# Attention and feed-forward on eight cores: 64-row and one-column matmuls all sent to the first tile of the array

## The chip, the cores and the metric

The kernel runs on all eight cores of one Trainium2 chip. Every core runs the same program on its own data. The metric is the device time in microseconds of the slowest core; lower is better.

The engines are named here as in the profile: PE is TensorE (PEld its weight loads), ACT is ScalarE, DVE is VectorE, POOL is GpSimd, and SP is SyncE, which here issues transfers only.

## What is computed

One layer with the norm behind each part: latent attention with a rotary part, then a gated feed-forward with int8 weights. The input is 2 sequences of 8192 tokens of 2048 values; there are 16 heads.

```python
q = rmsnorm(x @ wq_a.T) @ wq_b.T            # 16 heads x (128 plain + 64 rotary)
kv = x @ wkv_a.T                            # 512 latent + 64 rotary, shared by the heads
kv_x = rmsnorm(kv[..., :512]) @ wkv_b.T     # 16 heads x (128 key + 128 value)
qf = concat([q_nope, rope(q_pe)]); kf = concat([k_nope, rope(k_pe)])
attn = softmax(einsum('bqhd,bkhd->bhqk', qf, kf) / sqrt(192))
x = layernorm(x + einsum('bhqk,bkhd->bqhd', attn, v).reshape(b, s, 2048) @ wo.T)
x = layernorm(x + (silu(x @ w_gate * s_gate) * (x @ w_up * s_up)) @ w_down * s_down)
```

## The kernel before

Each core has 2048 query tokens (`T`) and all 8192 tokens (`S`) of their sequence as keys. Its stages follow one another with barriers between: queries (written to DRAM as `qfn` and `qfp`), the latent keys (kept in SBUF as `kv_c`, with the rotary key part `k_pe`), attention, the output projection with the first norm, and the feed-forward. Only attention is touched by the change.

Attention goes head by head, 16 of them. A head begins with its preparation. TensorE builds the keys `kf` (L769) and values `Vt` (L804) of the head from `kv_c`, and sums squares over the keys (L745 for the 128 plain rows, L747 for the 64 rotary rows) and over the queries (L830, L832). These sums come from matmuls with a column of ones as weights, so their output has one partition. VectorE takes maxima of them, and a bias for the exponential comes out of it (`bias`).

Then follows the loop over keys. `HF` is T // 2 = 1024, so a head has two halves of 1024 queries, and each half has 64 blocks of 128 keys. Such a block with its half is one item. `emit_scores(j)` makes the scores of an item in one of two PSUM tiles `scp` of 1024 columns: two matmuls of 512 columns over the 128 plain rows (L874) and two over the 64 rotary rows (L879, L883), then ScalarE's exponential of 128 x 1024 into `at_sb` (L900). `emit_av(j - 1)` follows in TensorE's order: two matmuls of values by weights into `avp` (L916), and two with the column of ones into `lp`, the row sums of the softmax (L920, L924).

The rotary score matmuls are placed on two tiles of the array. The first reads partitions 0 to 63, the second 64 to 127; `k_pe` holds the same 64 rows twice (it is written twice in the stage before), and so does `qfp`. The row sum matmuls are placed on two tiles as well, by their output: the first writes partition 0 of `lp`, the second partition 32. The matmuls with the same shapes in the preparation (L745, L747, L830, L832) give no position.

After the last item of a half comes `emit_post`: on ScalarE the logarithm of the row sums (L940, L941), the exponential of its negative (L946), on TensorE the broadcast of the result over the partitions (L950), a copy to SBUF (L954), and VectorE's scaling of the half's output (L958). The scores of the first item of the second half stand before `emit_post` of the first half in the order of the program.

Transfers of the stage are issued on SyncE's queue by the helper `GDma.dma` (L65), which rotates over a fixed number of semaphores; `qld` has six. Queries of head h + 1 are loaded at the start of head h: `qfn` with one transfer, `qfp` with two, one for each half of the partitions. VectorE waits for them (`qld.wait`) before the sums over the queries.

Of the kernel before, what the change touches and what calls it, by code (L numbers as in the profile page):

```python
# [6 lines left out]
BF16 = mybir.dt.bfloat16  # L7
I8 = mybir.dt.int8
AF = mybir.ActivationFunctionType
# [3 lines left out]
P = 128  # L13
B = 2
S = 8192
T = 2048
# [5 lines left out]
DR = 64  # L22
# [56 lines left out]
def build_program():  # L79
    nc = bass.Bass("TRN2", target_bir_lowering=False)  # L80
    t = nc.tensor
    sc = nc.scalar
    v = nc.vector
    g = nc.gpsimd
    s = nc.sync
# [26 lines left out]
    d_qfp = nc.dram_tensor("qfp_sp", [T // P, DR, NH, P], BF16,  # L112
                           kind=SCRATCH_KIND).ap()
# [19 lines left out]
    NKS = S // P  # L133
# [4 lines left out]
    def alloc(*args):  # L138
        cm = nc.sbuf_tensor(*args)
        hnd = cm.__enter__()  # L140
        ctx_stack.append(cm)
        return hnd
# [14 lines left out]
    ones_bf = alloc("ones_bf", [P, 1], BF16)  # L157
# [13 lines left out]
    with (nc.sbuf_tensor("c_sd", [1, H], F32) as c_sd,  # L171
# [12 lines left out]
        for dst, src, n in ((sd_bc, c_sd, H),):  # L184
            for j in range(0, n, 512):
# [3 lines left out]
                                 start=True, stop=True))  # L189
# [7 lines left out]
    if BUILD_PHASES >= 2:  # L197
# [51 lines left out]
        for seg in range(3):  # L249
# [3 lines left out]
                             start=True, stop=True))  # L253
# [28 lines left out]
        for i in range(NQT):  # L282
# [6 lines left out]
            for seg in range(3):  # L289
# [3 lines left out]
                for kc in range(16):  # L293
                    mm = t.matmul(ql_ps[sg_i % 2][:], xT[bx][:, kc, :],
                                  wqa[:, kc, seg * 512:(seg + 1) * 512],
                                  start=(kc == 0), stop=(kc == 15))
# [85 lines left out]
        for h in range(NH):  # L382
# [9 lines left out]
            for win in range(T // 512):  # L392
# [3 lines left out]
                for kc in range(12):  # L396
                    mm = t.matmul(qn_ps[iw % 2][:],
                                  wqbn[h % 2][:, kc, :],
                                  q_lora[:, kc, win * 512:(win + 1) * 512],
                                  start=(kc == 0), stop=(kc == 11))  # L400
# [10 lines left out]
        for ts in range(NQT):  # L411
# [12 lines left out]
            for kc in range(12):  # L424
# [3 lines left out]
                              stop=(kc == 11))  # L428
# [20 lines left out]
            for h in range(NH):  # L449
                mm = t.transpose(trp_ps[:, h * P:(h + 1) * P],  # L450
                                 qptok[ts % 2][:, h * DR:(h + 1) * DR], ident[:])
# [18 lines left out]
    if BUILD_PHASES >= 1:  # L470
        _snap = nc.snapshot_sems()
        kv_c = alloc("kv_c", [P, 4, S], BF16)
        k_pe = alloc("k_pe", [P, S], BF16)
# [186 lines left out]
    if BUILD_PHASES >= 3:  # L660
# [3 lines left out]
        HF = T // 2  # L664
        NCK = (HF + 511) // 512
        qfn = [alloc(f"qfn{i}", [P, T], BF16) for i in range(2)]
        qfp = [alloc(f"qfp{i}", [P, T], BF16) for i in range(2)]
        atb = alloc("at_sb", [P, 4, HF], BF16)
        sqb = [alloc(f"sqb{i}", [P, 512], BF16) for i in range(2)]
        sqp = [alloc(f"sqp{i}", [DR, 512], BF16) for i in range(2)]  # L670
# [35 lines left out]
        qld.dma(s, qfn[0][:], d_qfn[0])  # L706
        qld.dma(s, qfp[0].ap()[0:DR].rearrange("p (n f) -> p n f", f=P),
                d_qfp[:, :, 0, :].rearrange("n p f -> p n f"))
        qld.dma(s, qfp[0].ap()[DR:P].rearrange("p (n f) -> p n f", f=P),
                d_qfp[:, :, 0, :].rearrange("n p f -> p n f"))  # L710

        for h in range(NH):
            hb = h % 2
            if h + 1 < NH:
                if h >= 1:
                    _w(g, vvm, h * (S // 512))
                wlc.dma(g, wkvb[(h + 1) % 2][:], d_wkvb[h + 1])
                if h >= 1:
                    _w(s, scm, h * 2 * NKS)
                    _w(s, vsq, vsq.v)  # L720
                qld.dma(s, qfn[(h + 1) % 2][:], d_qfn[h + 1])
                qld.dma(s,
                        qfp[(h + 1) % 2].ap()[0:DR].rearrange(
                            "p (n f) -> p n f", f=P),
                        d_qfp[:, :, h + 1, :].rearrange("n p f -> p n f"))
                qld.dma(s,
                        qfp[(h + 1) % 2].ap()[DR:P].rearrange(
                            "p (n f) -> p n f", f=P),
                        d_qfp[:, :, h + 1, :].rearrange("n p f -> p n f"))

# [81 lines left out]
                    Vt[:, vg * 4:(vg + 1) * 4, :],  # L812
                    scp[vg % 2].ap()[:, 0:512].rearrange("p (sl f) -> p sl f", sl=4)))

            qld.wait(v, 3 * (h + 1))
            for qc in range(T // 512):
                if qc < 2:
                    _w(v, k2m)
# [46 lines left out]
            def emit_scores(j):  # L865
                qh, ks = items[j]
                q0 = qh * HF
                idx = h * 2 * NKS + j
                if idx >= 2:
                    _w(t, exd, idx - 1)  # L870
                if j < 2:
                    _w(t, vve)
                for o, wd in cks:
                    t.matmul(scp[idx % 2][:, o:o + wd],  # L874
                             kf[:, ks * P:(ks + 1) * P],
                             qfn[hb][:, q0 + o:q0 + o + wd],
                             start=True, stop=False)
                if HF == 1024:
                    t.matmul(scp[idx % 2][:, 0:512],  # L879
                             k_pe[0:DR, ks * P:(ks + 1) * P],  # L880
                             qfp[hb][0:DR, q0:q0 + 512],
                             start=False, stop=True, tile_position=(0, 0))
                    mm = t.matmul(scp[idx % 2][:, 512:1024],  # L883
                                  k_pe[DR:P, ks * P:(ks + 1) * P],
                                  qfp[hb][DR:P, q0 + 512:q0 + 1024],
                                  start=False, stop=True,
                                  tile_position=(DR, 0))
                else:
                    for o, wd in cks:
                        mm = t.matmul(scp[idx % 2][:, o:o + wd],  # L890
                                      k_pe[0:DR, ks * P:(ks + 1) * P],
                                      qfp[hb][0:DR, q0 + o:q0 + o + wd],
                                      start=False, stop=True)
                scm.inc(mm)
                _w(sc, scm)
                if j == 0:
                    _w(sc, bsd)
                if idx >= 4:
                    _w(sc, pat, idx - 3)
                exd.inc(sc.activation(atb[:, idx % 4, 0:HF],  # L900
                                      scp[idx % 2][:, 0:HF],
                                      AF.Exp, bias=bias[:, 0:1],
                                      scale=SCALE))

            def emit_av(j):
                qh, ks = items[j]
                idx = h * 2 * NKS + j
                ph = h * 2 + qh
                _w(t, exd, idx + 1)
                if ks == 0:  # L910
                    _w(t, bsd)
                    if ph >= 1:
                        _w(t, aod, ph)
                        _w(t, rbd, ph)
                for o, wd in cks:
                    t.matmul(avp[:, o:o + wd], Vt[:, ks, :],  # L916
                             atb[:, idx % 4, o:o + wd],
                             start=(ks == 0), stop=(ks == NKS - 1))
                if HF == 1024:
                    t.matmul(lp[0:1, 0:512], ones_bf[:],  # L920
                             atb[:, idx % 4, 0:512],
                             start=(ks == 0), stop=(ks == NKS - 1),
                             tile_position=(0, 0))
                    mm = t.matmul(lp[32:33, 512:1024], ones_bf[:],  # L924
                                  atb[:, idx % 4, 512:1024],
                                  start=(ks == 0), stop=(ks == NKS - 1),
                                  tile_position=(0, 32))
                else:
                    for o, wd in cks:
                        mm = t.matmul(lp[0:1, o:o + wd], ones_bf[:],  # L930
                                      atb[:, idx % 4, o:o + wd],
                                      start=(ks == 0), stop=(ks == NKS - 1))
                pat.inc(mm)

            def emit_post(qh):
                q0 = qh * HF
                ph = h * 2 + qh
                _w(sc, pat, (ph + 1) * NKS)
                if HF == 1024:
                    sc.activation(rl[:, 0:512], lp[0:1, 0:512], AF.Ln)  # L940
                    rcd.inc(sc.activation(rl[:, 512:1024], lp[32:33, 512:1024],  # L941
                                          AF.Ln))
                else:
                    rcd.inc(sc.activation(rl[:, 0:HF], lp[0:1, 0:HF], AF.Ln))
                _w(sc, rcd)
                rcd.inc(sc.activation(rl[:, 0:HF], rl[0:1, 0:HF], AF.Exp,  # L946
                                      scale=-1.0))
                _w(t, rcd)
                for o, wd in cks:
                    mm = t.matmul(lp[:, o:o + wd], onesr_f[:],  # L950
                                  rl[0:1, o:o + wd], start=True, stop=True)
                bcd.inc(mm)
                _w(sc, bcd)
                rbd.inc(sc.copy(rb[:], lp[:, 0:HF]))  # L954
                _w(v, rbd)
                if h >= 2 and qh == 0:
                    spl.wait(v, h - 1)
                aod.inc(v.scalar_tensor_tensor(aob[hb][:, q0:q0 + HF],  # L958
                                               avp[:, 0:HF], 1.0, rb[:, 0:HF],
                                               ALU.mult, ALU.mult))  # L960
# [420 lines left out]
```

How the kernel before makes its waits and increments, by code:

```python
def _w(eng, sem, val=None):  # L49
    eng.wait_ge(sem.h, sem.v if val is None else val)
# [9 lines left out]
    def dma(self, eng, dst, src):  # L60
        j = self.n % self.nslots
        prev = 16 * (self.n // self.nslots)
        if prev > 0:
            eng.wait_ge(self.s[j], prev)
        inst = eng.dma_start(dst, src).then_inc(self.s[j], 16)
        self.n += 1
        return inst
# [1 line left out]
    def wait(self, eng, k=None):  # L69
        k = self.n if k is None else k
        if k <= 0:
            return
        for j in range(self.nslots):
            cnt = (k - j + self.nslots - 1) // self.nslots
            if cnt > 0:
                eng.wait_ge(self.s[j], 16 * cnt)
# [2 lines left out]
def build_program():  # L79
# [252 lines left out]
                emit_qltr(i - 1)  # L332
        emit_qltr(NQT - 1)
        if "qlora" in d_tap:
            _w(s, qev)
            s.dma_start(d_tap["qlora"], q_lora[:]).then_inc(tap_sem.h, 16)
            tap_sem.v += 16
        xl.wait(s)
        s.wait_ge(wl.h, wl.v)
        s.wait_ge(wlg.h, wlg.v)
        s.wait_ge(tap_sem.h, tap_sem.v)
        nc.all_engine_barrier()
# [107 lines left out]
            _w(v, ptr)  # L453
            if ts >= 2:
                spp.wait(v, ts - 1)
            pev.inc(v.tensor_copy(qfpst[ts % 2][:], trp_ps[:]))
            _w(s, pev)
            spp.dma(s, d_qfp[ts],
                    qfpst[ts % 2].ap().rearrange("p (nh f) -> p nh f", nh=NH))
        spn.wait(s)
        spp.wait(s)
        s.wait_ge(wl.h, wl.v)
        tbl.wait(s)
        nc.all_engine_barrier()
        free_to(base)
```

## Time and profile before

| | us |
|---|---|
| median of 5 runs | 10204.18 |
| the runs | 9602.54 to 10442.61 |
| the profiled execution | 9604.36 |
| its span, slowest core | 9602.8 |
| TensorE busy in the span | 8392.6 |
| ScalarE busy | 3147.8 |
| VectorE busy | 1481.0 |

The table is read with some care. The profiled execution is one of its own, and it is near the shortest of the runs. The cores of the profile differ little: their spans are 9582.5 to 9602.8 us. Busy times overlap between engines, and a matmul's recorded duration overlaps that of the next one, so the distance between two starts tells what a matmul costs in a stream, and its duration does not.

### The profile page before, as it was taken

Reading aid. Unit: us, or ns where it says so; the run is one execution under the profiler, and the core shown is the slowest. Engines: PE = TensorE matmul, PEld = TensorE weight load, DVE = VectorE, ACT = ScalarE, POOL = GpSimd, SP = SyncE. Lnnn points to the kernel's source line nnn. Section 1 sums busy time; section 2 is a strip of 40 time slices with the busy share of each in tenths; the row PEclk is TensorE's granted clock in tenths of the full one; section 3 lists DMA queues with packets and bytes.
Section 4 is the critical chain, followed back from the end, with each engine's and each line's share of the span. In section 5 each row is a group of like instructions: output and inputs, shape, how many; then the busy total and the mean of one; then the engine's idle time right before and its main releaser. Section 6 shows DMA issues by size and latency. Waiting matters only on the chain. (4 is left out here: it accounts for less than half of the span.)

```text
span 9602.8 us, 115405 instructions; the slowest of 8 cores (9582.5 to 9602.8 us)
## 1 busy us (share of the span) xinstructions
PE 8392.6 (87%) x41904; PEld 3023.8 (31%) x41904; DVE 1481.0 (15%) x2732; ACT 3147.8 (33%) x3465; POOL 704.4 (7%) x1160
## 2 busy tenths in 40 slices
PE   7859899898998989989998988669979978988986
PEld 3326422222222222222222222234424433433432
DVE  2035410111001110111101110331011101111101
ACT  2205456454554546554564545011001000000000
POOL 0001000000000000000000000001221121122122
PEclk9979999999999999999999999789999999999998
DMA  4336200000000000000000001444565475466456
GB/s 62 79 72 104 46 8 1 8 8 8 7 2 8 8 8 7 2 8 8 8 1 8 7 3 24 139 138 150 179 213 173 150 230 182 149 196 211 149 181 205
DMA packets 329876, 757.58 MB, mean 79 GB/s; under 512 B 88323, under 2 KB 90371, under 8 KB 320773
## 3 DMA queue, kind: packets, MB, share of 16 engines
q0 software_dynamic: 235840, 609.59, 21.9%
q1 hardware_dynamic: 93510, 140.61, 4.9%
q8 instruction: 375, 6.14, 0.3%
q14 instruction: 151, 1.24, 0.0%
HBM read 491.41 MB, written 62.91 MB: 58 GB/s over the span
## 5 line engine op out<-in xcount | busy, mean ns | idle before, releaser
L900 ACT ACTIVATE at_sb<-scp,bias_sb 128x1024 bf16<-128x1024 f32 x2048 | 2278.5, 1113 | 1290.0 <-PE scp L883 1289.8
L916 PE MATMUL avp<-at_sb,V_sb 128*128 128x512 bf16 x4096 | 1262.2, 390 | 54.7 <-ACT at_sb L900 34.0
L874 PE MATMUL scp<-qfn,kf_sb 128*128 128x512 bf16 x4096 | 1276.0, 394 | 0.0
L1215 PE MATMUL e_d<-e_wd,e_fuse 128*128 128x512 bf16 x2048 | 802.5, 392 | 303.0 <-DMA e_wd<-wd 229.1
L1167 PE MATMUL e_g<-e_h1t,e_gw 128*128 128x512 bf16 x4096 | 936.0, 382 | 84.8 <-DVE e_fuse L1185 34.7
L1172 PE MATMUL e_u<-e_h1t,e_uw 128*128 128x512 bf16 x4096 | 925.8, 379 | 0.0
L883 PE MATMUL scp<-qfp,k_pe 64*128 64x512 bf16 x2048 | 809.9, 395 | 0.0
L879 PE MATMUL scp<-qfp,k_pe 64*128 64x512 bf16 x2048 | 809.7, 395 | 0.0
L1219 PE MATMUL e_d<-e_wd,e_fuse 128*128 128x512 bf16 x2048 | 801.9, 392 | 0.0
L924 PE MATMUL lp<-at_sb,ones_bf 128*1 128x512 bf16 x2048 | 781.1, 381 | 0.0
L920 PE MATMUL lp<-at_sb,ones_bf 128*1 128x512 bf16 x2048 | 781.0, 381 | 0.0
L1180 ACT ACTIVATE e_silu<-e_g,sg_sb 128x512 f32<-128x512 f32 x256 | 175.5, 687 | 1601.1 <-PE e_u L1172 1601.1
L958 DVE SCALAR_TENSOR_TENSOR aob<-avp,rb_sb 128x1024 bf16<-128x1024 f32 x32 | 39.2, 1225 | 3831.0 <-ACT rb_sb L954 3831.0
L1167 PEld LDWEIGHTS e_g<-e_h1t,e_gw 128*128 128x128 bf16 x4096 | 396.4, 98 | 594.0 <-issue 145.4
L1172 PEld LDWEIGHTS e_u<-e_h1t,e_uw 128*128 128x128 bf16 x4096 | 400.9, 98 | 483.2
L879 PEld LDWEIGHTS scp<-qfp,k_pe 64*128 64x128 bf16 x2048 | 189.7, 93 | 904.2 <-issue 904.2
L1261 ACT ACTIVATE e_sqj<-e_oc 128x2048 bf16<-128x2048 f32 x16 | 30.6, 1910 | 1312.4 <-DVE e_oc L1258 1312.4
L920 PEld LDWEIGHTS lp<-at_sb,ones_bf 128*1 128x1 bf16 x2048 | 162.2, 79 | 891.6 <-issue 891.6
L1185 DVE SCALAR_TENSOR_TENSOR e_fuse<-e_u,su_sb,e_silu 128x512 bf16<-128x512 f32 x256 | 191.9, 751 | 1621.8 <-ACT e_silu L1180 1621.8
L65 POOL DMA_DIRECT2D e_wd<-wd x512 | 362.4, 708 | 925.1 <-PE e_d L1219 907.5
L1215 PEld LDWEIGHTS e_d<-e_wd,e_fuse 128*128 128x128 bf16 x2048 | 204.1, 100 | 677.4 <-issue 491.4
L916 PEld LDWEIGHTS avp<-at_sb,V_sb 128*128 128x128 bf16 x4096 | 234.7, 97 | 535.4 <-issue 535.4
(155 smaller groups left out, 6276.1 us busy)
## 6 DMA issues: line engine op xcount, KB each, us to landing
e_wd<-wd POOLq DMA_DIRECT2D x512, 512.0 KB, 3.8
e_gw<-wg POOLq DMA_DIRECT2D x256, 512.0 KB, 3.5
e_uw<-wu POOLq DMA_DIRECT2D x256, 512.0 KB, 4.3
xw<-x_full POOLq DMA_DIRECT2D x64, 512.0 KB, 5.3
d_xo<-x_own SPq DMA_DIRECT2D x16, 1024.0 KB, 7.3
h_sp<-d_h1b SPq DMA_DIRECT2D x16, 1024.0 KB, 3.9
e_h1r<-h_sp SPq DMA_DIRECT2D x16, 1024.0 KB, 9.6
out<-e_ob SPq DMA_DIRECT2D x16, 1024.0 KB, 5.0
```

Source lines behind the costliest of these rows:

```text
L65: inst = eng.dma_start(dst, src).then_inc(self.s[j], 16)
L874: t.matmul(scp[idx % 2][:, o:o + wd], kf[:, ks * P:(ks + 1) * P], qfn[hb][:, q0 + o:q0 + o + wd], start=True, stop=False)
L879: t.matmul(scp[idx % 2][:, 0:512], k_pe[0:DR, ks * P:(ks + 1) * P], qfp[hb][0:DR, q0:q0 + 512], start=False, stop=True, tile_position=(0, 0))
L883: mm = t.matmul(scp[idx % 2][:, 512:1024], k_pe[DR:P, ks * P:(ks + 1) * P], qfp[hb][DR:P, q0 + 512:q0 + 1024], start=False, stop=True, til ...
L900: exd.inc(sc.activation(atb[:, idx % 4, 0:HF], scp[idx % 2][:, 0:HF], AF.Exp, bias=bias[:, 0:1], scale=SCALE))
L916: t.matmul(avp[:, o:o + wd], Vt[:, ks, :], atb[:, idx % 4, o:o + wd], start=(ks == 0), stop=(ks == NKS - 1))
L920: t.matmul(lp[0:1, 0:512], ones_bf[:], atb[:, idx % 4, 0:512], start=(ks == 0), stop=(ks == NKS - 1), tile_position=(0, 0))
L924: mm = t.matmul(lp[32:33, 512:1024], ones_bf[:], atb[:, idx % 4, 512:1024], start=(ks == 0), stop=(ks == NKS - 1), tile_position=(0, 32))
L1167: t.matmul(gup_ps[it % 2][:], gw[it % 2][:, kc, :], h1t[tt % 2][:, kc, :], start=(kc == 0), stop=(kc == 15))
L1172: mm = t.matmul(uup_ps[it % 2][:], uw[it % 2][:, kc, :], h1t[tt % 2][:, kc, :], start=(kc == 0), stop=(kc == 15))
L1215: t.matmul(dn_ps[j][:, 0:512], fuse[:, ic, tsl * P:(tsl + 1) * P], wdb[gli % 3][:, ici, 0:512], start=(ic == 0), stop=(ic == 63))
L1219: mm = t.matmul(dn_ps[j][:, 512:1024], fuse[:, ic, tsl * P:(tsl + 1) * P], wdb[gli % 3][:, ici, 512:1024], start=(ic == 0), stop=(ic == 63))
```

## The change

The tile `qfp` has 64 partitions instead of 128, and its second transfer per head goes. The wait for the loads counts two per head instead of three. In `emit_scores` both rotary matmuls read partitions 0 to 63 of `k_pe` and `qfp`, without a tile position. In `emit_av` both row sum matmuls write partition 0 of `lp`, without a tile position. `emit_post` takes one logarithm over 1024 columns of partition 0. The second copy of `k_pe` is still written in the stage before.

```diff
-        qfp = [alloc(f"qfp{i}", [P, T], BF16) for i in range(2)]
+        qfp = [alloc(f"qfp{i}", [DR, T], BF16) for i in range(2)]
...
-                qld.dma(s,
-                        qfp[(h + 1) % 2].ap()[DR:P].rearrange(
                             "p (n f) -> p n f", f=P),
                         d_qfp[:, :, h + 1, :].rearrange("n p f -> p n f"))
...
-            qld.wait(v, 3 * (h + 1))
+            qld.wait(v, 2 * (h + 1))
...
-                if HF == 1024:
-                    t.matmul(scp[idx % 2][:, 0:512],
-                             k_pe[0:DR, ks * P:(ks + 1) * P],
-                             qfp[hb][0:DR, q0:q0 + 512],
-                             start=False, stop=True, tile_position=(0, 0))
-                    mm = t.matmul(scp[idx % 2][:, 512:1024],
-                                  k_pe[DR:P, ks * P:(ks + 1) * P],
-                                  qfp[hb][DR:P, q0 + 512:q0 + 1024],
-                                  start=False, stop=True,
-                                  tile_position=(DR, 0))
-                else:
-                    for o, wd in cks:
-                        mm = t.matmul(scp[idx % 2][:, o:o + wd],
-                                      k_pe[0:DR, ks * P:(ks + 1) * P],
-                                      qfp[hb][0:DR, q0 + o:q0 + o + wd],
-                                      start=False, stop=True)
+                for o, wd in cks:
+                    mm = t.matmul(scp[idx % 2][:, o:o + wd],
+                                  k_pe[0:DR, ks * P:(ks + 1) * P],
+                                  qfp[hb][0:DR, q0 + o:q0 + o + wd],
+                                  start=False, stop=True)
...
-                if HF == 1024:
-                    t.matmul(lp[0:1, 0:512], ones_bf[:],
-                             atb[:, idx % 4, 0:512],
-                             start=(ks == 0), stop=(ks == NKS - 1),
-                             tile_position=(0, 0))
-                    mm = t.matmul(lp[32:33, 512:1024], ones_bf[:],
-                                  atb[:, idx % 4, 512:1024],
-                                  start=(ks == 0), stop=(ks == NKS - 1),
-                                  tile_position=(0, 32))
-                else:
-                    for o, wd in cks:
-                        mm = t.matmul(lp[0:1, o:o + wd], ones_bf[:],
-                                      atb[:, idx % 4, o:o + wd],
-                                      start=(ks == 0), stop=(ks == NKS - 1))
+                for o, wd in cks:
+                    mm = t.matmul(lp[0:1, o:o + wd], ones_bf[:],
+                                  atb[:, idx % 4, o:o + wd],
+                                  start=(ks == 0), stop=(ks == NKS - 1))
...
-                if HF == 1024:
-                    sc.activation(rl[:, 0:512], lp[0:1, 0:512], AF.Ln)
-                    rcd.inc(sc.activation(rl[:, 512:1024], lp[32:33, 512:1024],
-                                          AF.Ln))
-                else:
-                    rcd.inc(sc.activation(rl[:, 0:HF], lp[0:1, 0:HF], AF.Ln))
+                rcd.inc(sc.activation(rl[:, 0:HF], lp[0:1, 0:HF], AF.Ln))
```

## Rows read from the trace of the kernel before

**Rows 1.** The page: span, and busy time with share and instructions.
```profile
span 9602.8 us, 115405 instructions; the slowest of 8 cores (9582.5 to 9602.8 us)
...
PE 8392.6 (87%) x41904; PEld 3023.8 (31%) x41904; DVE 1481.0 (15%) x2732; ACT 3147.8 (33%) x3465; POOL 704.4 (7%) x1160
```

**Rows 2.** Busy by stage, attention: length, PE, PEld, DVE, ACT, POOL; clock, DMA share, GB/s.
```profile
1070.00:5977.00 4907.00, 4479.27 (x22304) 1254.76 (x22304) 620.23 (x1328) 2574.38 (x2480) 8.46 (x16) 0.94 0.03 7
```

**Rows 3.** Groups by line, 1070 to 5977 us: busy, mean ns, idle before, releasers.
```profile
L900 ACT ACTIVATE at_sb<-scp,bias_sb 128x1024 bf16<-128x1024 f32 x2048 | 2278.5, 1113 | 1290.0 <-PE scp L883 1289.8
...
L916 PE MATMUL avp<-at_sb,V_sb 128*128 128x512 bf16 x4096 | 1262.2, 390 | 54.7 <-ACT at_sb L900 34.0 <-DVE aob L958 20.7
```

**Rows 4.** Timeline of one item: start, duration, engine, line; idle before and its releaser.
```profile
3298.68 0.60 PE L874 MATMUL scp<-qfn,kf_sb 128*128 128x512 bf16 x2
3299.21 0.09 PEld L879 LDWEIGHTS scp<-qfp,k_pe 64*128 64x128 bf16 x1 [0.42 <-issue]
...
3299.21 0.39 PE L879 MATMUL scp<-qfp,k_pe 64*128 64x512 bf16 x1
3299.22 0.39 PE L883 MATMUL scp<-qfp,k_pe 64*128 64x512 bf16 x1
...
3299.54 0.60 PE L916 MATMUL avp<-at_sb,V_sb 128*128 128x512 bf16 x2
3299.76 1.11 ACT L900 ACTIVATE at_sb<-scp,bias_sb 128x1024 bf16<-128x1024 f32 x1 [0.60 <-PE scp L883]
...
3300.07 0.38 PE L920 MATMUL lp<-at_sb,ones_bf 128*1 128x512 bf16 x1
...
3300.07 0.38 PE L924 MATMUL lp<-at_sb,ones_bf 128*1 128x512 bf16 x1
...
3300.38 0.61 PE L874 MATMUL scp<-qfn,kf_sb 128*128 128x512 bf16 x2
...
3301.47 1.11 ACT L900 ACTIVATE at_sb<-scp,bias_sb 128x1024 bf16<-128x1024 f32 x1 [0.59 <-PE scp L883]
```

**Rows 5.** Busy by stretch inside the loop, columns as in rows 2.
```profile
3294.00:3390.00 96.00, 96.00 (x451) 22.79 (x450) 0.00 (x0) 62.39 (x57) 0.00 (x0) 1.00 0.00 1
```

**Rows 6.** Timeline of PE in the feed-forward: runs of 16 plain matmuls.
```profile
9001.51 3.62 PE L1167 MATMUL e_g<-e_h1t,e_gw 128*128 128x512 bf16 x16
9004.96 3.62 PE L1172 MATMUL e_u<-e_h1t,e_uw 128*128 128x512 bf16 x16
```

**Rows 7.** Timeline in a head's preparation: matmuls without a tile position.
```profile
3241.74 0.38 PE L745 MATMUL lp<-sqb,ones_bf 128*1 128x512 bf16 x1 [0.29 <-DVE mstat L759]
3242.05 0.08 PEld L747 LDWEIGHTS lp<-kpe2s,ones_bf 64*1 64x1 bf16 x1 [0.26 <-issue]
3242.05 0.37 PE L747 MATMUL lp<-kpe2s,ones_bf 64*1 64x512 bf16 x1
...
3242.35 1.04 PE L769 MATMUL scp<-kv_c,wkvb 128*128 128x512 bf16 x4
```

**Rows 8.** Timeline of PE in the query stage: transposes in a 128 x 64 tile.
```profile
640.89 1.88 PE L450 MATMUL trp_ps<-ident_bf,qptok 128*64 128x128 bf16 x16 [4.76 <-DVE qptok L445]
```

**Rows 9.** Timeline of PE between two halves of a head.
```profile
3400.63 3.63 PE L950 MATMUL lp<-rl_sb,onesr_f 1*128 1x512 f32 x4 [2.78 <-ACT rl_sb L946]
3404.20 1.03 PE L874 MATMUL scp<-qfn,kf_sb 128*128 128x512 bf16 x2
3405.16 0.60 PE L879 MATMUL scp<-qfp,k_pe 64*128 64x512 bf16 x1
```

**Rows 10.** Timeline of ACT at the end of a half: row sums.
```profile
3398.17 0.57 ACT L940 ACTIVATE rl_sb<-lp 1x512 f32<-1x512 f32 x1
3398.75 0.59 ACT L941 ACTIVATE rl_sb<-lp 1x512 f32<-1x512 f32 x1
3399.43 1.05 ACT L946 ACTIVATE rl_sb<-rl_sb 1x1024 f32<-1x1024 f32 x1
```

**Rows 11.** Transfers issued in the stage: queue, count, size each, median us to landing.
```profile
qfp<-qfp_sp SPq DMA_DIRECT2D x32, 256.0 KB, 6.5
```

More of the change, by code:

```diff
@@ L708, in build_program @@
                 d_qfp[:, :, 0, :].rearrange("n p f -> p n f"))
-        qld.dma(s, qfp[0].ap()[DR:P].rearrange("p (n f) -> p n f", f=P),
-                d_qfp[:, :, 0, :].rearrange("n p f -> p n f"))
         for h in range(NH):
@@ L723, in build_program @@
                         qfp[(h + 1) % 2].ap()[0:DR].rearrange(
-                            "p (n f) -> p n f", f=P),
-                        d_qfp[:, :, h + 1, :].rearrange("n p f -> p n f"))
-                qld.dma(s,
-                        qfp[(h + 1) % 2].ap()[DR:P].rearrange(
                             "p (n f) -> p n f", f=P),
```

## Prediction

> **What bounds the kernel now.** I began with the page of the profile. TensorE is busy for 8392.6 us of a span of 9602.8 us, so it is the first suspect [rows 1]. A share of the whole span hides stages with different limits, so the second view is the busy time by stage: the attention stage, the only one that the diff touches, runs from about 1070 us to 5977 us. It is 4907 us long, TensorE is busy for 4479.27 us of it and ScalarE for 2574.38 us, and the DMA engines are busy for a share of 0.03 [rows 2]. Transfers don't bound it. ScalarE waits in all 1290.0 us before its exponentials (L900), and what ends those waits is the last score matmul (L883); TensorE waits 54.7 us in all before its L916 [rows 3]. So the loop over keys is paced by TensorE.
>
> The third view is the timeline of one item. An item is one block of 128 keys against 1024 queries, and each of 16 heads has 128 of them: 2048 items. In each the order on TensorE is: two score matmuls (L874), the pair L879 and L883, two value matmuls (L916), the pair L920 and L924 [rows 4]. The next item's L874 starts 3300.38 - 3298.68 = 1.70 us after this one's, and two exponentials stand 1.71 us apart, of which 1.11 us are work. In a stretch of 96.00 us inside the loop TensorE is busy for 96.00 us at a granted clock of 1.00, that is at the 2.4 GHz level [rows 5]. The recorded duration of a matmul overlaps the next one's, so I go by starts, not by durations.
>
> Which starts matter: in a long run of plain matmuls, 16 of 512 columns take 9004.96 - 9001.51 = 3.45 us, 0.2156 us each [rows 6]. The two L874 agree: 0.60 - 0.39 = 0.21 us from the first start to the second [rows 4]. Now the pair: L879 starts at 3299.21, L883 at 3299.22, and L916 at 3299.54. Two matmuls of 512 columns fit in 0.33 us, less than 2 x 0.2156 = 0.43, so they do stream at the same time. L920 and L924 start both at 3300.07, and L874 follows 0.31 us later. Where the shape of the tile changes there is a toll: from the second L874 (at about 3298.68 + 0.21 = 3298.89) to L879 are 0.32 us, and from the second L916 (3299.75) to L920 0.32 us. The weight load of L879 sits at the start of its own matmul, after 0.42 us in which that path was idle [rows 4]: it wasn't made ahead. So an item is two steps of about 0.21 us and four of 0.31 to 0.33 us, 1.70 us in all. The reading that decides the forecast is that the four tolls, each 0.32 - 0.2156 = about 0.10 us, eat almost all that running two pairs at once saves: eight plain steps would be 8 x 0.2156 = 1.72 us. What the change is worth hangs on whether the tolls go with the pairs.
>
> **The change, part by part.** Score part: both 64-row matmuls now read partitions 0 to 63 and go to the same tile, so the second follows the first. Row sums: both one-column matmuls now write partition 0, the same again. No matmul is added or removed, and each keeps its 512 columns.
>
> (1) Do the tolls stay? Both edits drop the explicit tile position, but the operands keep 64 rows, and one column. The kernel has such matmuls without a position: L745 (128 rows, one column) and L747 (64 rows, one column) in the preparation of a head. L745 starts at 3241.74, L747 at 3242.05, L769 (full tile) at 3242.35: 0.31 and 0.30 us, the same toll, with L747's weight load again at its own start [rows 7]. No idle time is shown before L747 or L769. So the toll belongs to the shape and not to the position, and the four changes of shape in an item stay. Gain from this: 0; its other bound, all four tolls gone, is rival A.
>
> (2) The second matmul of each pair. It used to start 0.01 us (L883) or 0.00 us (L924) after the first, and will start one full step later. Inside one shape a step is 0.2156 us [rows 6] if its weight load is made ahead, and 0.31 us [rows 7] if not. I take 0.2156: the pairs L874 and L916 load new weights into the same rows in 0.21 us [rows 4], and 16 transposes in a tile of 128 x 64 stand in 1.88 us, at most 0.12 us each, each with its own weight load [rows 8]. Per item (0.2156 - 0.01) + (0.2156 - 0.00) = 0.42 us (0.421); over 2048 items 863 us. Nothing covers it: TensorE has no idle time in the loop [rows 5]. ScalarE's 1.11 us per item stays below the new 2.12 us, so its idle time only grows.
>
> (3) At the start of each of the 32 half heads the clock is at the 1.2 GHz level: there the second L874 starts 1.03 - 0.60 = 0.43 us after the first, and the start of the next group is later still [rows 9]. TensorE has stood still shortly before, 2.78 us, waiting for the exponent of the row sums. If about four pairs per half head pay 0.43 instead of 0.2156, that is 4 x 0.21 x 32 = 27 us more. If the clock comes back after the same time rather than after the same work it is nothing. Against it, TensorE waits 54.7 us over the stage before L916 [rows 3], and the second score item of a half head lies in front of that wait: up to 0.43 x 32 = 14 us may vanish there. Together between -14 and +27; I take +8.
>
> (4) The logarithm of the sums, on the way of the stall between halves: two of 1 x 512 (0.57 and 0.59 us, from 3398.17 to 3399.34, 1.17 us) become one of 1 x 1024. The nearest rows for it are the exponent of 1 x 1024 at 1.05 us [rows 10] and the exponential from PSUM at 1.11 us [rows 4]: 0.06 to 0.12 us less, 2 to 4 us over 32. I take -3.
>
> (5) One transfer per head less. The 32 transfers of qfp carry 256.0 KB and land in 6.5 us [rows 11]; 16 of them go. They are issued a whole head, some 300 us, ahead, and the queue of SyncE does nothing else in the loop; the cover is that lead, and even without it 16 x 6.5 = 104 us is all that there is. Worth 0. The wait of VectorE changes its count with the number of transfers; it waits for nothing later than before. The slots are reused later, so no new wait.
>
> **The sum.** 863 + 8 - 3 = +868 us. The profiled execution took 9604.36 us, so 9604 + 868 = 10,472 us, a factor of 1.090. That execution stands at the bottom of the five runs, whose median is 10,204.18, 1.062 times as long. The added time is TensorE streaming, which stretches with whatever stretches the loop, so I carry the factor and not the difference: 10,204 x 1.090 = 11,126 us for a median like the one shown. An execution like the profiled one would give 10,472.
>
> **The rivals.**
> A: the tolls go with the tile positions (not slower). It decides if L879 starts 0.22 us after the second L874. Then an item is 8 x 0.2156 = 1.725 instead of 1.705, +41 us over 2048, with (4) +38: 9,642 us, or 10,245 against the median, within 2%. For it: the explicit positions are what the diff takes out. Against it: rows 7, where no position is given and the toll is paid. It needs all four tolls to go: each that stays costs 0.10 x 2048 = 205 us.
> B: the second matmul of a pair isn't loaded ahead either. Then both pairs cost one 0.31 step more: (0.31 - 0.01) + 0.31 = 0.61 us per item, 1,249 us, with (4) +1,246: 10,850, a factor of 1.130, or 11,528 against the median. For it: no row shows two following matmuls of 512 columns in a tile of 64 x 128 or of one column. Against it: rows 4 and 8.
> C: the pairs' second matmul is covered by something that I miss, for instance that the loop is really paced by the round trip from scores through the exponential. Then nothing changes: 9,604, or 10,204. Against it stands TensorE's full 96.00 us [rows 5], and a ScalarE that idles 0.60 us in each item [rows 4].
>
> By the Trainium skill, "TensorE: Matmul & The Clock Gate", Part 3, a weight load overlaps matmuls under way only where the row group differs. After the change both matmuls of the 64-row pair are in the same row group, so by this rule the second load would be exposed: that is rival B. The trace disagrees for the full tile, where L874 and L916 repeat their row group at 0.21 us, so I give it little.
> The page "TensorEngine Tiling (Array Packing)", Key Properties, has it that a change of tiling mode drains the engine and a change of tile doesn't. By that rule the four tolls stay, which speaks against rival A; the 0.31 us steps agree.
>
> **How the numbers follow.** The forecast 0.86; B 0.06; A 0.05; C 0.02; 0.01 for a gain that I can't place. A measurement of this kernel can tell about 2% from no change. Faster 0.01, within 2% 0.07 (A and C), slower 0.92. The range holds the forecast in both its forms: below, an execution like the profiled one with the lower bound of (3), 9604 + 863 - 14 - 4 = 10,449, widened to 10,430; above, the slowest run shown with the factor, 10,442.61 x 1.090 = 11,382, and the upper bound of (3), 11,400. A, B at the median and C lie outside with 0.13.
>
> **What would show it.** Starts in the timeline of one item: the second 64-row matmul 0.21 to 0.22 us after the first, the second one-column matmul the same, the steps around each pair still 0.31 to 0.33 us; exponentials 2.13 us apart (1.725 for A, 2.32 for B, 1.71 for C). The busy time of ScalarE stays, its idle time before L900 grows by some 860 us. The attention stage is 4907 + 868 = 5,775 us long, and the stages before and after it keep their length. The forecast is wrong if the first 64-row matmul starts 0.22 us after the score matmul, or if the second shows a weight load that starts with it.

## The result, and the profile after

The changed kernel is slower: 10,964.46 us median of 6 runs (10,451.74 to 11,035.95), beside 10,200.58 us for the kernel before (9,602.54 to 10,486.96, 10 runs). The ratio of undisturbed runs is 1.0853, with a 95% interval of 1.0751 to 1.0955. The profiled execution took 10,452.42 us, 848 us more than that of before. Executions of either kernel differ by up to 10%, because the granted clock falls on some cores in some of them; below, two kernels are therefore compared by profiled cores with about the same granted clock, and mostly by the length of the attention stage.

The page of the changed kernel, span and busy time:

```profile
span 10450.9 us, 115338 instructions; the slowest of 8 cores (10422.9 to 10450.9 us)
...
PE 9271.3 (89%) x41904; PEld 3066.3 (29%) x41904; DVE 1480.8 (14%) x2732; ACT 3141.8 (30%) x3433; POOL 703.7 (7%) x1160
```

TensorE runs the same 41904 matmuls as in [rows 1] and is busy 879 us longer; no other engine is busy for longer, and its own weight loads take 42 us more (3066.3 against 3023.8). The attention stage of the changed kernel, from its first transfer to the first one of the output projection (length, PE, PEld, DVE, ACT, POOL, granted clock, DMA share, GB/s), and a stretch inside the loop:

```profile
1066.07:6822.76 5756.69, 5353.79 (x22304) 1295.05 (x22304) 619.88 (x1328) 2568.59 (x2448) 8.46 (x16) 0.94 0.02 5
```

```profile
3300.00:3400.00 100.00, 100.00 (x377) 19.89 (x376) 0.00 (x0) 52.33 (x48) 0.00 (x0) 1.00 0.00 1
```

The stage is 5756.69 us long where it was 4907 us [rows 2]: 850 us, the whole difference. Inside the loop TensorE has no idle time and a granted clock of 1.00, as in [rows 5]. One item in the timeline of the changed kernel (L868 are the plain scores, L873 the rotary ones, L899 the values, L903 the row sums, L883 the exponential):

```profile
3300.16 0.60 PE L868 MATMUL scp<-qfn,kf_sb 128*128 128x512 bf16 x2
3300.69 0.11 PEld L873 LDWEIGHTS scp<-qfp,k_pe 64*128 64x128 bf16 x2 [0.42 <-issue]
3300.70 0.60 PE L873 MATMUL scp<-qfp,k_pe 64*128 64x512 bf16 x2
...
3301.23 0.61 PE L899 MATMUL avp<-at_sb,V_sb 128*128 128x512 bf16 x2
3301.45 1.11 ACT L883 ACTIVATE at_sb<-scp,bias_sb 128x1024 bf16<-128x1024 f32 x1 [0.74 <-PE scp L873]
3301.77 0.09 PEld L903 LDWEIGHTS lp<-at_sb,ones_bf 128*1 128x1 bf16 x2 [0.42 <-issue]
3301.77 0.59 PE L903 MATMUL lp<-at_sb,ones_bf 128*1 128x512 bf16 x2
3302.29 0.11 PEld L868 LDWEIGHTS scp<-qfn,kf_sb 128*128 128x128 bf16 x2 [0.44 <-issue]
3302.29 0.61 PE L868 MATMUL scp<-qfn,kf_sb 128*128 128x512 bf16 x2
```

This is to be read beside [rows 4]. An item now lasts 3302.29 - 3300.16 = 2.13 us and not 1.70. Each of the four groups takes 0.52 to 0.54 us from its start to the next one's: one step of 0.21 or 0.22 us, then a toll step of 0.31 to 0.32. The second L873 starts 0.60 - 0.39 = 0.21 us after the first, taking the duration of a single 64-row matmul from [rows 4]. The weight load of the first L873 still stands at its own start, after 0.42 us in which the load path was idle. The second load follows at once: the two together take 0.11 us, so it is done while the first L873 streams.

### The profile page after: what moved, and what is told of

Its sections match the earlier page's. It is cut to its first block and busy times, and to the rows that moved or that the text cites. A ratio compares the mean times of both kernels' runs of the same rounds, so it can differ in the third digit from the quotient of the medians.

```text
span 10450.9 us, 115338 instructions; the slowest of 8 cores (10422.9 to 10450.9 us)
## 1 busy us (share of the span) xinstructions
PE 9271.3 (89%) x41904; PEld 3066.3 (29%) x41904; DVE 1480.8 (14%) x2732; ACT 3141.8 (30%) x3433; POOL 703.7 (7%) x1160
## 5 line engine op out<-in xcount | busy, mean ns | idle before, releaser
L883 ACT ACTIVATE at_sb<-scp,bias_sb 128x1024 bf16<-128x1024 f32 x2048 | 2277.7, 1113 | 2145.5 <-PE scp L873 2145.3
L899 PE MATMUL avp<-at_sb,V_sb 128*128 128x512 bf16 x4096 | 1259.0, 390 | 37.6 <-ACT at_sb L883 23.4
L868 PE MATMUL scp<-qfn,kf_sb 128*128 128x512 bf16 x4096 | 1275.5, 394 | 0.0
L873 PE MATMUL scp<-qfp,k_pe 64*128 64x512 bf16 x4096 | 1263.9, 389 | 0.0
L903 PE MATMUL lp<-at_sb,ones_bf 128*1 128x512 bf16 x4096 | 1230.4, 382 | 0.0
L899 PEld LDWEIGHTS avp<-at_sb,V_sb 128*128 128x128 bf16 x4096 | 234.8, 98 | 931.8 <-issue 931.8
L868 PEld LDWEIGHTS scp<-qfn,kf_sb 128*128 128x128 bf16 x4096 | 233.9, 98 | 925.5 <-issue 925.2
L873 PEld LDWEIGHTS scp<-qfp,k_pe 64*128 64x128 bf16 x4096 | 226.7, 94 | 903.7 <-issue 903.7
L903 PEld LDWEIGHTS lp<-at_sb,ones_bf 128*1 128x1 bf16 x4096 | 175.6, 81 | 887.6 <-issue 887.6
L1011 PE MATMUL wo_ps<-wot_sb,ao_all 128*128 128x512 bf16 x1024 | 268.0, 424 | 156.5 <-DVE d_h1b L1022 82.2
```

The source lines that it names most:

```text
L868: t.matmul(scp[idx % 2][:, o:o + wd], kf[:, ks * P:(ks + 1) * P], qfn[hb][:, q0 + o:q0 + o + wd], start=True, stop=False)
L873: mm = t.matmul(scp[idx % 2][:, o:o + wd], k_pe[0:DR, ks * P:(ks + 1) * P], qfp[hb][0:DR, q0 + o:q0 + o + wd], start=False, stop=True)
L883: exd.inc(sc.activation(atb[:, idx % 4, 0:HF], scp[idx % 2][:, 0:HF], AF.Exp, bias=bias[:, 0:1], scale=SCALE))
L899: t.matmul(avp[:, o:o + wd], Vt[:, ks, :], atb[:, idx % 4, o:o + wd], start=(ks == 0), stop=(ks == NKS - 1))
L903: mm = t.matmul(lp[0:1, o:o + wd], ones_bf[:], atb[:, idx % 4, o:o + wd], start=(ks == 0), stop=(ks == NKS - 1))
L1011: mm = t.matmul(wo_ps[half][:, ow * 512:(ow + 1) * 512], ao[:, hv, tt * P:(tt + 1) * P], wot[:, hv, o0:o0 + 512], start=(hv == 0), stop=(h ...
```

## The experiments

Each kernel keeps whatever is not in its diff.

### One part at a time

In the cuts of code below, `...` and a remark behind `#` stand for what is left out.

```diff
 # e1: the kernel before, with the score part of the change
-                    t.matmul(scp[...], k_pe[0:DR, ...], qfp[hb][0:DR, ...],
-                             tile_position=(0, 0))      # rotary, first half of the columns
-                    mm = t.matmul(scp[...], k_pe[DR:P, ...], qfp[hb][DR:P, ...],
-                                  tile_position=(DR, 0))
+                for o, wd in cks:
+                    mm = t.matmul(scp[...], k_pe[0:DR, ...], qfp[hb][0:DR, ...])
```

> The kernel before with the score part of the change alone: both rotary matmuls go to the first tile, the row sums stay a pair on two tiles. My theory (a matmul that has to follow costs a full step of 0.2156 us, the tolls at changes of shape stay): an item goes from 1.705-1.71 us to 1.92 us, 2048 x 0.21 = +430 us, less some 10 us of waits at the starts of the halves, so a span near 10,025 us. Rival (the cost sits in the row sums alone, because the two tiles of the rotary pair were slowed by something that now goes): span stays within 50 us of 9,603. The row sums' edit must then carry the other part: the two parts add up to 848 us.

Its attention stage on core 0 (granted clock 0.939 over the span), with the same columns:

```profile
1062.61:6393.66 5331.05, 4852.64 (x21952) 1264.38 (x22304) 620.72 (x1328) 2576.47 (x2480) 8.47 (x16) 0.94 0.03 6
```

The stage is 5331 us, 424 more than before (the matmul count of 21952 means that some records are missing from the trace); seven of the eight spans lie between 10,004.0 and 10,024.4 us, where 10,025 was expected. The other part:

```diff
 # e2 and e8: the kernel before, with the row sum part of the change
-                    mm = t.matmul(lp[32:33, 512:1024], ..., tile_position=(0, 32))
+                for o, wd in cks:
+                    mm = t.matmul(lp[0:1, o:o + wd], ones_bf[:], atb[...])
-                    sc.activation(rl[:, 0:512], lp[0:1, 0:512], AF.Ln)   # and rows 32:33
+                rcd.inc(sc.activation(rl[:, 0:HF], lp[0:1, 0:HF], AF.Ln))
```

> The kernel before with the row sum part alone (both one-column matmuls to partition 0, and one logarithm of 1 x 1024). My theory: the item goes to 1.92 us, 2048 x 0.2156 = +441 us, less 3 us for the logarithm and some 10 us of waits, a span near 10,030 us. Rival: one of the parts carries nearly all of the 848 us and this one is at 9,603 or at 10,440.

This profile had a granted clock of 0.883 to 0.896 on every core, against 0.937 before, and spans of 10,320.5 to 10,412.6 us. Its item was 1.92 us, as expected, but its lengths can't be set beside the others. In its other execution four cores kept 0.940 or 0.941, with spans of 9,993.5 to 10,005.6 us, where the cores of the kernel before that kept 0.935 to 0.937 have 9,579.1 to 9,612.1: some 400 us more. For its trace it was run again:

> The same as the row sum part alone, to see its attention stage at the granted clock of the kernel before: 4,906 + 441 - 15 = about 5,330 us, as for the rotary part alone (5,331). A stage of 5,400 us at an unchanged clock would mean that this part costs more than its steps.

Four of its cores kept 0.935 to 0.938. The attention stage of core 0, and an item from its timeline:

```profile
1089.07:6400.07 5311.00, 4833.73 (x21952) 1246.25 (x22304) 620.16 (x1328) 2570.88 (x2448) 8.45 (x16) 0.94 0.03 6
```

```profile
3295.74 0.60 PE L874 MATMUL scp<-qfn,kf_sb 128*128 128x512 bf16 x2
3296.28 0.39 PE L879 MATMUL scp<-qfp,k_pe 64*128 64x512 bf16 x1
3296.29 0.39 PE L883 MATMUL scp<-qfp,k_pe 64*128 64x512 bf16 x1
3296.60 0.61 PE L916 MATMUL avp<-at_sb,V_sb 128*128 128x512 bf16 x2
3297.14 0.59 PE L920 MATMUL lp<-at_sb,ones_bf 128*1 128x512 bf16 x2
3297.66 0.60 PE L874 MATMUL scp<-qfn,kf_sb 128*128 128x512 bf16 x2
```

The stage is 5311 us, 404 more than before, some 20 less than I expected. The rotary pair still starts together and the item is 1.92 us: only the row sums pay. The two parts give 424 + 404 = 828 us; the changed kernel's stage is 850 us longer on its slowest core, and 5744.11 - 4907 = 837 on its core 0. Neither part carries it alone, and they add up within some 20 us. In the loop the parts are equal: averaged over the items at the 2.4 GHz level, two exponentials stand 1.708 us apart in the kernel before, 1.920 in e1 and in e8, and 2.133 in the changed kernel.

### No change of shape at all

The four tolls had been put down to the shape of the tile by three rows of the preparation only [rows 7]. Here the loop has one shape:

```diff
 # e3: on top of the changed kernel
+        v.memset(ones128[:], 1.0); v.memset(qfp[i][DR:P, :], 0.0)
-                                  k_pe[0:DR, ...], qfp[hb][0:DR, ...]
+                                  k_pe[:, ...], qfp[hb][:, ...]       # 128 rows, upper 64 times zero
-                    mm = t.matmul(lp[0:1, o:o + wd], ones_bf[:], ...)
+                    mm = t.matmul(lp[:, o:o + wd], ones128[:], ...)   # 128 columns
```

> The changed kernel with all eight matmuls of an item in the full shape of the array: the rotary matmuls read all 128 rows of k_pe against queries whose upper 64 rows are zero, and the row sums take 128 columns of ones instead of one. No pair runs at the same time. My theory (the toll is paid where the shape changes): no toll in the loop, an item of 8 x 0.2156 = 1.725 us, 0.02 us above the kernel before, a span near 9,603 + 41 - 20 = 9,620 us, no difference to the kernel before that can be told, and 830 us below the changed kernel. Rival (the toll is paid where the weights come from another tensor, or on any new weights after a group): the item stays at 2.13 us and the span at 10,450 us.

Timeline of TensorE on core 7, one item:

```profile
3299.76 0.59 PE L872 MATMUL scp<-qfn,kf_sb 128*128 128x512 bf16 x2
3300.20 0.59 PE L877 MATMUL scp<-qfp,k_pe 128*128 128x512 bf16 x2
3300.63 0.59 PE L903 MATMUL avp<-at_sb,V_sb 128*128 128x512 bf16 x2
3301.06 0.59 PE L907 MATMUL lp<-at_sb,ones 128*128 128x512 bf16 x2
3301.49 0.59 PE L872 MATMUL scp<-qfn,kf_sb 128*128 128x512 bf16 x2
```

```profile
1067.12:5987.06 4919.94, 4500.92 (x22304) 2015.07 (x22304) 623.76 (x1331) 2572.53 (x2448) 8.45 (x16) 0.94 0.03 6
```

Every group takes 0.43 or 0.44 us, two plain steps, and the item 1.73 us. The order and the sources of the weights are those of the changed kernel (`ones128` stands for `ones_bf`), with a weight load for each of the eight matmuls, and yet the tolls are gone: they belong to the shape, and the rival falls. The stage is 4920 us, 13 more than that of the kernel before. A kernel that makes use of no second tile, and multiplies by 64 rows of zeros, is as quick in this loop as the one that runs two pairs at once. Its median of 6 executions was 10,247.76 us beside 10,101.56 us for the kernel before, but its clock was lower on one die or both in each of them. The cores that kept 0.940 or 0.941 have spans of 9,591.1 to 9,616.8 us, and those of the kernel before at 0.935 to 0.937 have 9,579.1 to 9,612.1: some 10 us, or 0.1%, apart, as in the attention stage.

### Three changes of shape instead of four

```diff
 # e4: the kernel before, other order on TensorE; emit_av lags by two items
-                    emit_scores(j)              # plain j, rotary j
-                    emit_av(j - 1)              # values j-1, sums j-1
+                emit_plain(j, j - 2)            # plain scores j, values j-2
+                emit_rotary(j)                  # rotary pair j, exponential j
+                emit_sums(j - 2)                # row sum pair j-2
```

> The kernel before, both pairs on two tiles, in another order: the two plain score matmuls of item j, the two value matmuls of item j - 2, then the rotary pair of item j, then the row sum pair of item j - 2. Three changes of shape per item instead of four. My theory (one toll of 0.10 us per change of shape, whichever shapes they are): 1.60 us per item, 2048 x 0.10 = -205 us, and up to 30 us back at the 32 ends of halves, where the logarithm now stands behind a later exponential: a span of 9,400 to 9,430 us, faster by 2%. Rival (each narrow pair pays for going in and for coming out, whatever stands beside it): item 1.70 us, span 9,600 to 9,640 us. Second rival (the exponential cannot keep up with the new order): idle time of TensorE inside the loop, item above 1.65 us.

One item on core 7:

```profile
3299.95 0.61 PE L875 MATMUL scp<-qfn,kf_sb 128*128 128x512 bf16 x2
3300.40 0.59 PE L890 MATMUL avp<-at_sb,V_sb 128*128 128x512 bf16 x2
3300.92 0.39 PE L899 MATMUL scp<-qfp,k_pe 64*128 64x512 bf16 x1
...
3301.24 0.38 PE L929 MATMUL lp<-at_sb,ones_bf 128*1 128x512 bf16 x1
...
3301.56 0.60 PE L875 MATMUL scp<-qfn,kf_sb 128*128 128x512 bf16 x2
```

The values follow the plain scores 0.45 us later instead of 0.53, with no shape between them. Going from the 64-row shape straight to the one-column shape costs one toll step of 0.32 us, not two. The item is 1.61 us in this timeline, and 1.602 averaged over the items at the 2.4 GHz level, so one change of shape less is worth 1.708 - 1.602 = 0.106 us. The attention stage of core 6:

```profile
1063.97:5746.54 4682.57, 4202.73 (x21952) 1411.08 (x22304) 620.10 (x1328) 2576.46 (x2480) 8.45 (x16) 0.93 0.03 7
```

It is 224 us shorter than before: 2048 x 0.106 = 217 in the loop, and nothing of the 30 us that I expected to pay back at the ends of halves. The shortest execution took 9,379.28 us, somewhat less than expected, beside 9,608.07 us for the kernel before on the same chip. The medians, 9,981.54 and 10,101.56 us, include executions at lower clocks. A price per change of shape holds; one per narrow pair doesn't. The second rival, an exponential that can't keep up, falls with the item as well.

The same order with everything on the first tile:

> The changed kernel (all on the first tile) in the regrouped order, three changes of shape per item instead of four. If a toll belongs to each change of shape and does not depend on pairing: an item of 2.03 us instead of 2.13, attention 218 us shorter than the changed kernel's 5,757, about 5,530 us. If tolls are paid by the tiles that run together: no change, 5,750 us.

```profile
3299.71 0.60 PE L869 MATMUL scp<-qfn,kf_sb 128*128 128x512 bf16 x2
3300.15 0.59 PE L884 MATMUL avp<-at_sb,V_sb 128*128 128x512 bf16 x2
3300.68 0.60 PE L893 MATMUL scp<-qfp,k_pe 64*128 64x512 bf16 x2
3301.21 0.59 PE L912 MATMUL lp<-at_sb,ones_bf 128*1 128x512 bf16 x2
3301.74 0.60 PE L869 MATMUL scp<-qfn,kf_sb 128*128 128x512 bf16 x2
```

```profile
1061.57:6612.13 5550.56, 5089.89 (x21952) 1448.52 (x22304) 619.97 (x1328) 2568.46 (x2448) 8.46 (x16) 0.94 0.02 5
```

2.03 us per item and 5550.56 us of attention (core 6, granted clock 0.941), some 20 more than expected and 206 less than the changed kernel's slowest core and 194 less than its core 0. The saving is that of e4 within 30 us, and per item it is the same (2.133 - 2.027 = 0.106 us, averaged as above), so the toll and the concurrency of the pairs are independent of each other: changes of shape are paid at the same rate whether pairs run together or not.

### Versions that also shorten the ends of halves

Between two halves TensorE stands still for the logarithm and broadcasts its result at the lower clock [rows 9, 10]. Two kernels take that away.

```diff
 # e5: on top of e3, whose row sums stand on all partitions
-                bcd.inc(mm)   # broadcast of rl by TensorE
+                rcd.inc(sc.activation(rb[:], lp[:, 0:HF], AF.Ln))
+                bcd.inc(v.tensor_copy(avs[:], avp[:, 0:HF]))     # frees avp
+                rbd.inc(sc.activation(rb[:], rb[:], AF.Exp, scale=-1.0))
```

> The eight full-shape matmuls per item of the earlier run, and besides the row sums, which then stand on all 128 partitions, are used as they are: logarithm and exponential over 128 x 1024, no broadcast by TensorE, and VectorE copies avp to SBUF at once so that the next half can begin. My theory: the loop keeps its 1.73 us per item, and of the 20 us per head that TensorE loses around the two ends of halves (2.8 us for the logarithm, 3.6 us for the broadcast at the lower clock, and matmuls at the lower clock after it) some 16 go: attention from 4920 to about 4,665 us, span near 9,360 us. Rival: the time at the ends of halves is ScalarE's, not TensorE's, and the stage stays at 4,900 us.

```profile
1062.49:5800.36 4737.87, 4368.16 (x22176) 1987.13 (x22176) 661.96 (x1363) 2534.26 (x2416) 8.46 (x16) 0.96 0.03 6
```

The stage is 4737.87 us (core 7) against 4919.94 for e3: 182 less, where 255 were expected. The rival, that nothing is gained, falls, but I over-sized the gain, and where the missing 73 us went is not shown.

```diff
 # e7: on top of e4
+                avc.inc(v.tensor_copy(avs[qh][:], avp[:, 0:HF]))  # end of a half
+                if h >= 1 and tc in (2, 4):                       # next head's preparation
+                    emit_scale(h - 1, tc // 2 - 1)                # broadcast into avp, then scale
```

> The regrouped order with both pairs on two tiles (three changes of shape), and besides the ends of halves no longer stop TensorE: VectorE copies avp to SBUF, the logarithm frees lp, and the broadcast of the reciprocal sums is issued in the preparation of the next head, into avp. My theory: 1.605 us per item as in the regrouped run, 4,685 us of attention less some 13 us per head: about 4,480 us, span near 9,180 us, 4 to 5% below the kernel before. Rival: the broadcasts now stop the preparation for as long as they stopped the loop, and attention stays near 4,680 us.

Stage and two groups of e7 on core 4, whose granted clock was 0.937 over the span:

```profile
1062.91:5659.87 4596.96, 4243.76 (x22304) 1416.16 (x22304) 661.65 (x1360) 2540.74 (x2448) 8.45 (x16) 0.94 0.03 7
```

```profile
L915 PE MATMUL avp<-at_sb,V_sb 128*128 128x512 bf16 x4096 | 1227.7, 382 | 30.3 <-ACT rl_sb L975 26.2 <-ACT at_sb L945 4.1
...
L720 PE MATMUL avp<-rl_sb,onesr_f 1*128 1x512 f32 x128 | 90.2, 839 | 3.5 <-DVE aob L726 2.0 <-DVE avs_sb L980 1.6
```

The broadcast (L720) waits 3.5 us in all, but it is the same 128 matmuls as ever, and part of the wait for the logarithm is left (L975, 26.2 us). Two losses are new: the plain scores (L898) wait 19.8 us for the exponential, and the preparation's matmuls into `lp` and `kf` (L766, L768, L790) are busy for 107.7, 109.0 and 308.1 us where those of the kernel before (L745, L747, L769) take 98.0, 96.3 and 289.8. The stage is 86 us shorter than e4's, where 205 were expected, and 310 shorter than that of the kernel before. The least of its executions took 9,306.07 us; beside it the kernel before had 9,644.12. A second timing:

> The regrouped order with the broadcast moved into the next head's preparation, timed again against the kernel before. Its attention stage was 4,597 us where the kernel before has 4,906, so the ratio is expected at (9,603 - 309) / 9,603 = 0.968, between 0.96 and 0.975. A ratio above 0.98 would mean that the time saved in attention is given back in the later stages.

Medians of 11 executions each were 9,843.98 and 10,142.02 us, a ratio of 0.971, inside the range expected. None of these executions, of either kernel, kept its clock on both dies (the least took 9,692.41 and 9,966.68 us), so this is a ratio of medians without an interval. Single dies did: the cores that kept 0.936 to 0.939 have spans of 9,263.7 to 9,294.4 us here and 9,577.7 to 9,605.1 in the kernel before, a ratio of 0.967. The stage was again 5756.74 - 1158.42 = 4598 us on core 0, by the starts of its first transfer and of the output projection's. This version beats both kernels.

## Why the prediction was right, point by point

The direction, the mechanism and the size held. The sum was 868 us for an execution like the profiled one; 848 were measured. The factor forecast was 1.090, the measured ratio 1.0853, and 1.090 lies in its interval. One small term, that of step 3, had the wrong sign.

**The stage and its bound.** All of the difference is in attention, and TensorE has no gap in the loop. ScalarE's idle time before its exponential grew from 1290.0 us [rows 3] to 2145.5:

```profile
L883 ACT ACTIVATE at_sb<-scp,bias_sb 128x1024 bf16<-128x1024 f32 x2048 | 2277.7, 1113 | 2145.5 <-PE scp L873 2145.3
...
L899 PE MATMUL avp<-at_sb,V_sb 128*128 128x512 bf16 x4096 | 1259.0, 390 | 37.6 <-ACT at_sb L883 23.4 <-DVE aob L926 14.2
...
L918 PE MATMUL lp<-rl_sb,onesr_f 1*128 1x512 f32 x128 | 87.7, 818 | 76.8 <-ACT rl_sb L914 76.8
L912 ACT ACTIVATE rl_sb<-lp 1x1024 f32<-1x1024 f32 x32 | 32.3, 1009 | 21.7 <-PE lp L903 21.7
```

That is +855.5 us, near the 860 forecast, while its work in them stayed (2278.5 and 2277.7). Rival C, a cover for the second matmuls, falls.

**Step 1, the tolls stay.** Right: L868 to L873 is 0.53 us, of which 0.21 are the step. Rival A asked for 0.43. e3 shows that rival A had the right price with the wrong cause: without tolls an item is 1.73 us and the stage is within 13 us of the kernel before. But dropping the tile positions doesn't drop them; only filling the shape does.

**Step 2, a full step each.** Right, and the largest term: averaged over the items at the 2.4 GHz level, 2.133 - 1.708 = 0.425 us per item, 871 us over 2048, where 863 were forecast. Its two parts have the same step, 1.920 - 1.708 = 0.212 us, or 434 us each; the stages of e1 and e8 grew by 424 and 404, so 10 and 30 us came back outside of the steps. The second weight load is made ahead in the 64-row and in the one-column shape, and rival B falls: it asked for 2.32 us per item. The rule of the Trainium skill ("TensorE: Matmul & The Clock Gate", Part 3) that a load overlaps only into another row group is not what this case shows: the second L873 has the row group of the first and starts 0.21 us after it.

**Step 3, the starts of halves.** The term had the wrong sign. I took +8 out of -14 to +27. What is left of the total for it is 848 - 871 + 5 = -18 us, a little below that range; it is a small difference of large numbers, good to some 10 us. The waits before L899 fell by 54.7 - 37.6 = 17 us [rows 3], more than the 14 that I allowed, since the wait for VectorE (20.7 to 14.2 us) shrank too. At the middle of a head, TensorE in the kernel before (the last row sums ahead of the broadcast of [rows 9]) and then in the changed kernel:

```profile
3397.47 0.38 PE L920 MATMUL lp<-at_sb,ones_bf 128*1 128x512 bf16 x1
```

```profile
3429.77 0.59 PE L903 MATMUL lp<-at_sb,ones_bf 128*1 128x512 bf16 x2
3432.76 3.54 PE L918 MATMUL lp<-rl_sb,onesr_f 1*128 1x512 f32 x4 [2.40 <-ACT rl_sb L914]
3436.23 1.03 PE L868 MATMUL scp<-qfn,kf_sb 128*128 128x512 bf16 x2
3437.19 1.03 PE L873 MATMUL scp<-qfp,k_pe 64*128 64x512 bf16 x2
```

From the start of the last row sums to the broadcast are 3432.76 - 3429.77 = 2.99 us, where there were 3400.63 - 3397.47 = 3.16. That is 0.17 less although the second row sum now takes a step of its own. The reason stands in ScalarE's timeline at this place of the changed kernel:

```profile
3429.45 1.11 ACT L883 ACTIVATE at_sb<-scp,bias_sb 128x1024 bf16<-128x1024 f32 x1 [1.02 <-PE scp L873]
3430.46 1.01 ACT L912 ACTIVATE rl_sb<-lp 1x1024 f32<-1x1024 f32 x1
3431.56 1.05 ACT L914 ACTIVATE rl_sb<-rl_sb 1x1024 f32<-1x1024 f32 x1
```

The logarithm follows the last exponential without a gap, as it did before (the exponential at 3397.16, the logarithm at 3398.17), so it is ScalarE that sets this place and the extra step, 0.2156 us, lies under its exponential. That is 16 x 0.2156 = 3 us which I had counted as bare. At the 16 ends of heads no exponential of a next item stands there, and the step is bare: the logarithm waits for the row sums at 16 places, 18.7 us in all before and 21.7 now. The rows of the kernel before for the logarithm and the broadcast are these:

```profile
L950 PE MATMUL lp<-rl_sb,onesr_f 1*128 1x512 f32 x128 | 105.4, 968 | 86.3 <-ACT rl_sb L946 86.3
...
L941 ACT ACTIVATE rl_sb<-lp 1x512 f32<-1x512 f32 x32 | 18.8, 587 | 0.4
L940 ACT ACTIVATE rl_sb<-lp 1x512 f32<-1x512 f32 x32 | 18.5, 578 | 18.7 <-PE lp L924 18.7
```

TensorE's waits before the broadcast are 86.3 us in the kernel before and in e1, and 76.8 in e8 and in the changed kernel, so these 9.5 us (5 of them step 4) go with the row sums. They are not the whole difference of 20 us between e1 and e8; the rest stays open.

The clock is at the 1.2 GHz level after this place as before (1.03 us for two matmuls, L868 and L873 alike), so second matmuls do cost 0.43 us there, as forecast: in the trace 75 second L873 and 39 second L903 start over 0.35 us after the first, 114 in all or 3.6 per half head, and 15 fewer second L868 and L899 do than L874 and L916 before, together (114 - 15) x 0.2156 = 21 us. What I had left out is the broadcast. Its 128 matmuls are busy for 87.7 us instead of 105.4 (a mean of 818 ns instead of 968; single ones take from 587 to 1188 ns in both kernels), 18 us less. By these rows 871 - 17 - 9.5 + 21 - 18 = 848 us. That sum is an estimate of mine, made after the fact; why the broadcasts were shorter is not shown.

**Step 4, the logarithm.** 1009 ns against 578 + 587 = 1165 ns in two (the means of L940 and L941 above): 0.156 us, 5 us over 32, where 3 were taken. Right in kind, a little more.

**Step 5, the transfer.** Nothing to be seen, as forecast: ScalarE, VectorE and TensorE wait for no `qfp`.

**From the sum to the median.** The forecast of 11,126 us is 162 above the measured median of 10,964. The sum itself is 20 us off (10,472 against 10,452); the rest comes from carrying the factor to the median. The medians are 1.049 times (10,964.46 / 10,452.42) and 1.062 times (10,204.18 / 9,604.36) as long as the profiled executions. No step of the sum covers in how many executions the clock falls: six more executions of the changed kernel on record took 10,762.94 to 11,154.64 us, with a median of 11,114 and a lower clock on one die or both in each, and over all twelve the median is 11,015. So the six runs don't show that the changed kernel loses less to the clock; the distance to the forecast is within what six runs scatter.

## What to carry to other kernels

Price a pair of narrow matmuls on two tiles by starts, with the matmuls around it: it saved 0.21 us here and paid two tolls of 0.10 to 0.11 us for being narrow, so padding to the full shape came out the same and left the order free. If narrow matmuls stay, keep them on two tiles, and put groups of one shape side by side: the regrouped order took 224 us off the stage without touching a matmul. Dropping the tile position while the shape stays narrow is the worst of the three, for it keeps the tolls and gives up the concurrency.

## What the runs showed of the hardware

- A change of tile shape costs 0.10 to 0.11 us at the 2.4 GHz level (0.106 us per item by e4 against the kernel before, and by e6 against the changed kernel), for each of the changes seen: full to 64 rows, 64 rows to full, full to one column, one column to full, and in e4 from 64 rows straight to one column (0.32 us from start to start instead of 0.2156).
- A narrow weight load is not much cheaper: in the kernel before, the one-column loads of L920 have a mean of 79 ns, the full ones of L916 97 ns.
- The loop can run at a granted clock of 1.00 with all eight cores at work (the stretch shown above); in other executions of the same kernels the cores of a die had means down to 0.78 over the span. What decides it isn't shown here.
